# Mamba layer on one core: the gate's input products moved behind softplus, with a new table of places for the side work

## The chip, the cores and the metric

The kernel runs on one core of a Trainium2 chip. The metric is the device time of one execution in microseconds (us). Five engines work on their own instruction streams, each strictly in order, and wait for each other by semaphores: TensorE (PE), VectorE (DVE), ScalarE (ACT), GpSimd (POOL), and SyncE (SP), which only starts DMA transfers.

## The reference, cut to what matters

Two layers follow each other, each with a layernorm before and after and a residual; the second (a mixture-of-experts FFN with LoRA) is untouched. The first, for 16 sequences of 512 steps of 256 values:

```
xz = layernorm(x) @ W_in.T ; xc, z = split(xz)           # 512 channels each
xc = silu(causal_conv4(xc) + conv_b)
dt, B, C = split(xc @ W_x.T)                              # 64, 16, 16
delta = softplus(dt @ W_dt.T + b_dt)
h[t] = exp(delta * A)[t] * h[t-1] + (delta * B * xc)[t]   # 16 states for each channel
y = sum over states of h * C + Dp * xc
x = x + layernorm((y * silu(z)) @ W_out.T)
```

## The kernel before, in words

**Units.** The recurrence of one sequence is cut into 64 *units*: 16 states (n, called *turns*) by 4 channel chunks of 128 (i). A unit is one scan of 128 x 512 on VectorE (L634). Unit q = 4n + i is scanned with `da` (ScalarE's exp, L497) and `bx_ps[i]` (TensorE transposes `v` into it; `v` is made on GpSimd, four products for a turn, L363). Five units later (`behind`) TensorE transposes h back into `ht_ps` and the result, scaled by C, is added up: for the states in `SHARED` by ScalarE into `part` (L515), which a GpSimd-started accumulating DMA adds to `part_sum`, and for the others by VectorE into `y_acc` (L617, L620). So a unit in which VectorE adds is longer than one in which it only scans: with turns shared, units 5 to 12, 21 to 24, 33 to 36, 41 to 44, 49 to 52 and 57 to 60 hold a scan alone.

**Side work.** While sequence m is scanned, the same streams carry pieces of its neighbours, each put behind a unit by a table of numbers (`X_IN = (11, 15, ...)` means behind units 11, 15, ...): `prep(m+1)` (transposing the normalised x, the products with W_in for xc and z, four taps of the convolution on ScalarE and GpSimd, silu, the W_x products, softplus, delta, u and its transposes), `tail(m-1)` (transposing the sums into `side`, `y1` = y + Dp*xc on VectorE, the gate y1*silu(z) on GpSimd, the output products, statistics), `late(m-2)` and `residual(m-2)` (the last normalisation on VectorE, L605, and the addition of x on GpSimd, L340, always behind unit 8), `norm(m+2)`. The order inside an engine is therefore fixed: whoever waits holds back all that stands behind it on that engine.

**Waits that matter here.** All of `side` (two PSUM banks) is passed on by semaphores: a W_in product waits until ScalarE has copied the one before out of its bank. `v` of turn n has two buffers: it can be made once TensorE has used turn n-2, and TensorE's first transpose of turn n waits for all four of its products. The first scan of turn n waits for the last h transposes of turn n-2 (they stand at unit 4n on TensorE, behind the `bx` transposes of that unit). An h transpose into one of the two `ht_ps` banks waits until the one two before has been taken, by VectorE's addition or by ScalarE's scaled copy:

```
pe.wait_ge(scan_done, UNITS * m + DC * (n + 1))
if i >= 2:
    pe.wait_ge(*taken(m, n, i - 2))
```

GpSimd's residual holds back what follows it until VectorE has normalised all four pieces of o:

```
if q == 8:
    pool.wait_ge(yn_done, TT * (s + 1))
```

Silu needs another activation table than exp and ln, so ScalarE loads a table before and after it (L431, L434).

Of the kernel before, what the change touches and what calls it, by code (L numbers as in the profile page):

```python
# [95 lines left out]
def mamba_phase(nc, x, w, x2_dram, consts, stage, next_weights):  # L96
    ident, eps, one = consts
    with ExitStack() as ctx:
# [71 lines left out]
        conv_step = sem("conv_step")  # L170
        z_raw_ready = sem("z_raw_ready")
        xc_ready = sem("xc_ready")
        dtr_done = sem("dtr_done")
        bc_done = sem("bc_done")
        dt_raw_ready = sem("dt_raw_ready")
# [43 lines left out]

        PIECES = UNITS + 2  # L220

        XN_FLIP = (0, 1)
        ACC_FLIP = (6, 7, 8, 9)
        X_IN, Z_IN = ((11, 15, 18, 25), (21, 30, 32, 34))
        OUT = (20, 24, 28, 36, 37, 39, 40, 42)
        DT_IN = (43, 44, 45, 46)
        DT = (47, 50, 53, 54)
        BC_IN = (50, 51, 53, 54)
        U_FLIP = (55, 57, 59, 61)

        XN_COPY, IN_COPY = ((3, 4), 1)
        SILU, DT_COPY, BC_COPY = (38, 45, 54)
        SOFTPLUS = (48, 51, 53, 54)
        U_COPY = (54, 57, 59, 61)
        O_COPY = (37, 44)
        RSTD, RSTD2 = (37, 61)

        GATE = (9, 10, 13, 15)
        CONV = ((18, 19, 21), (22, 23, 24), (25, 26, 27), (30, 31, 32))

        Y1 = (6, 7, 8, 9)
        DELTA = (49, 53, 56, 58)
        STATS, NORM = ((30, 31, 32, 33), (39, 41, 42, 44))
        STATS2 = (42, 44, 49, 50)
        NORM2 = (1, 2, 3, 4)

        IN_ORDER = sorted(X_IN + Z_IN)

        def behind(m, q):

# [9 lines left out]
        def in_bank(s, at):  # L260

            return IN_ORDER.index(at) % 2 if isinstance(s, int) and s == 0 else 0

        def in_before(s, at, which):

            turns = 2 if isinstance(s, int) and s == 0 else 1
            return sum(a in which for a in IN_ORDER[:max(0, IN_ORDER.index(at) - turns + 1)])

        block = ctx.enter_context(nc.Block())

# [35 lines left out]
        def _(pool):  # L306
# [21 lines left out]
            def tail(s, par, q):  # L328
                if q in GATE:
                    c = GATE.index(q)  # L330
                    pool.wait_ge(u_tp, DC * up_to(s + 2))
                    pool.wait_ge(y1_done, DC * s + c + 1)
                    nc.gpsimd.tensor_tensor(g[:, c], y1[:, c], zs[:, par, c], ALU.mult).then_inc(g_done, 1)


# [55 lines left out]

        @block.scalar
        def _(act):
            def norm(s, q):
                if q == RSTD:

                    act.wait_ge(mv_done, TT * (s + 1))
                    nc.scalar.activation(lnv[:, :], mv[:, :, 1], ACT.Ln, bias=eps[:, 0:1]).then_inc(lnv_done, 1)
                    act.wait_ge(lnv_done, s + 1)
                    nc.scalar.activation(rstd[:, :], lnv[:, :], ACT.Exp, scale=-0.5).then_inc(rstd_done, 1)  # L400

            def prep(s, par, q):
# [6 lines left out]
                for c in range(DC):  # L409
                    if q == X_IN[c] + IN_COPY:  # L410

                        if begun(DC * (s - 2) + c + 1):
                            act.wait_ge(y1_done, DC * (s - 2) + c + 1)
                            act.wait_ge(u_ready, DC * (s - 1))
                        if begun(DC * s + c - 1):
                            act.wait_ge(conv_step, (TAPS - 1) * (DC * s + c - 1))
                        act.wait_ge(xin_done, DC * s + c + 1)
                        for k in range(TAPS - 1):
                            nc.scalar.activation(tap[:, c % 2, k], side[:, in_bank(s, X_IN[c])], ACT.Copy, scale=conv_w[:, c, k:k + 1])\
                                .then_inc(tap_step, 1)  # L420
                        nc.scalar.activation(xc[:, par, c], side[:, in_bank(s, X_IN[c])], ACT.Identity, bias=conv_b[:, c:c + 1],  # L421
                                             scale=conv_w[:, c, TAPS - 1:TAPS]).then_inc(tap_ready, 1)
                    if q == Z_IN[c] + IN_COPY:

                        if begun(DC * (s - 2) + c + 1):
                            act.wait_ge(g_done, DC * (s - 2) + c + 1)
                        act.wait_ge(zin_done, DC * s + c + 1)
                        nc.scalar.activation(zs[:, par, c], side[:, in_bank(s, Z_IN[c])], ACT.Copy).then_inc(z_raw_ready, 1)
# [88 lines left out]
            def main(m, par, edge):  # L517
                first, last = edge == 0, edge == SEQS - 1
                ahead = edge in (None, 0, 1)
                for n in range(NS):  # L520
                    for i in range(DC):

                        if n + 1 < NS:
                            decay(m, par, n + 1, i)
                        elif not last:
                            decay(m + 1, 1 - par, 0, i)
                        if DC * n + i >= DC + LAG or not first:
                            ms, t = behind(m, DC * n + i)
# [138 lines left out]
        def _(pe):  # L667
# [9 lines left out]
            def prep(s, par, q):  # L677
                if q in XN_FLIP:
                    k = XN_FLIP.index(q)
                    pe.wait_ge(xn_done, TT * (s + 1))  # L680
                    if begun(DC * s):
                        pe.wait_ge(u_t_ready, DC * s)
                    flip(side[:, k], [xs[:, j, k * P:(k + 1) * P] for j in range(TT)]).then_inc(xn_tp, 1)
                for c in range(DC):
                    for start, first_col, done in ((X_IN, 0, xin_done), (Z_IN, DI, zin_done)):
                        e = q - start[c]
                        if e == 0:
                            pe.wait_ge(xn_t_ready, MC * (s + 1))
                            if begun(DC * (s - 1)):
                                pe.wait_ge(y1_done, DC * (s - 1))  # L690
                            if begun(DC * s + in_before(s, q, X_IN)):
                                pe.wait_ge(tap_ready, DC * s + in_before(s, q, X_IN))
                            if begun(DC * s + in_before(s, q, Z_IN)):
                                pe.wait_ge(z_raw_ready, DC * s + in_before(s, q, Z_IN))
                        if e in range(MC):
                            cols = slice(first_col + c * P, first_col + (c + 1) * P)
                            last = mm(side[:, in_bank(s, start[c])], w_in[:, e, cols], xn_t[:, e], e == 0, e == MC - 1)
                            if e == MC - 1:
                                last.then_inc(done, 1)
                if q in DT_IN:  # L700
                    c = DT_IN.index(q)
                    pe.wait_ge(xc_ready, 2 * s + 1)
                    pe.wait_ge(z_raw_ready, DC * (s + 1))
# [29 lines left out]
            def tail(s, par, q):  # L733
                if q in ACC_FLIP:
# [2 lines left out]
                    pe.wait_ge(part_added, 16 * SUMS * (s + 1))  # L737
                    if c < 2:
                        pe.wait_ge(u_t_ready, DC * up_to(s + 2))
                        pe.wait_ge(xn_t_ready, MC * up_to(s + 3))  # L740
                    else:
                        pe.wait_ge(y1_done, DC * s + c - 1)
# [914 lines left out]
```

## Time and profile before

| what | value |
|---|---|
| median of 3 runs | 3286.78 us (3284.68 to 3290.34) |
| the profiled execution's own time | 3289.55 us, span 3287.7 us |
| busy: PE, DVE, ACT, POOL | 2951.4, 2625.3, 2035.7, 1855.0 us |
| granted TensorE clock, mean | 0.972 |
| scans (L634) | 1024, 1227.4 us busy, 165.5 us idle before them |
| Mamba part, FFN part | to about 1945 us, from there to the end |

Busy shares are averages over two quite different parts; only the first, Mamba part is touched. There the rows to read are what VectorE waited for ahead of its scans, and the timeline, which shows which engine was late. Idle time of ScalarE or GpSimd alone costs nothing unless something of theirs is late for VectorE.

### The profile page before, as it was taken

How to read it: one execution, taken by the hardware profiler on the slowest of the kernel's cores; microseconds unless marked ns; L12 is line 12 of the kernel's file. 1: busy time of each engine (PE TensorE's matmuls, PEld its weight loads, DVE VectorE, ACT ScalarE, POOL GpSimd, SP SyncE). 2: the span in 40 equal slices, each digit the busy share in tenths (PEclk: the TensorE clock that was granted, in tenths of full speed). 3: DMA queues.
4: the chain of work that ended last, by engine and by line, in shares of the span. 5: the costliest groups of instructions: out<-in, count | busy, mean ns of one | idle time of the engine just before them, and what ended most of it. 6: DMA issues, size and time to landing. Idle time of an engine off the chain costs nothing. (4 is left out here: it accounts for less than half of the span.)

```text
span 3287.7 us, 51828 instructions
## 1 busy us (share of the span) xinstructions
PE 2951.4 (90%) x17184; PEld 2338.3 (71%) x17184; DVE 2625.3 (80%) x3736; ACT 2035.7 (62%) x3310; POOL 1855.0 (56%) x1941
## 2 busy tenths in 40 slices
PE   5888988898898889889889748999999999999998
PEld 3666666667766666766666636888888888888886
DVE  1998898899899889889988965777777777777765
ACT  5877877787787787778778533444444444444443
POOL 3676667667567666756766522444444444444444
PEclk7999999999999999999999978999999999999999
DMA  1223233323333333322332330000000000000000
GB/s 38 57 65 83 54 71 71 71 65 72 71 65 72 71 65 71 71 65 62 68 78 52 76 116 13 20 20 20 20 20 20 20 20 20 20 20 20 27 14 20
DMA packets 67298, 161.38 MB, mean 49 GB/s; under 512 B 4128, under 2 KB 53536, under 8 KB 54240
## 3 DMA queue, kind: packets, MB, share of 16 engines
q0 software_dynamic: 13824, 100.67, 15.1%
q1 hardware_dynamic: 53216, 57.41, 5.5%
q8 instruction: 145, 2.38, 0.3%
q14 instruction: 113, 0.93, 0.1%
HBM read 40.62 MB, written 16.78 MB: 17 GB/s over the span
## 5 line engine op out<-in xcount | busy, mean ns | idle before, releaser
L634 DVE TENSOR_TENSOR_SCAN stage<-stage,bx_ps 128x512 f32<-128x512 f32 x1024 | 1227.4, 1209 | 165.5 <-PE ht_ps L674 100.2
L674 PE MATMUL ht_ps<-ident,stage 128*128 128x128 f32 x4096 | 640.9, 280 | 125.6 <-DVE y_acc L620 96.9
L1112 POOL TENSOR_TENSOR stage<-stage 128x512 f32<-128x512 f32 x256 | 335.9, 1312 | 731.8 <-DVE stage L1386 441.8
L674 PEld LDWEIGHTS bx_ps<-ident,stage 128*128 128x128 f32 x4096 | 492.3, 144 | 344.5 <-issue 172.7
L363 POOL TENSOR_SCALAR stage<-u_t,bc 128x512 f32<-128x512 f32 x1024 | 707.7, 792 | 49.8 <-PE bx_ps L674 38.0
L674 PE MATMUL bx_ps<-ident,stage 128*128 128x128 f32 x4096 | 641.0, 280 | 89.2 <-POOL stage L363 87.6
L497 ACT ACTIVATE stage<-delta,a_neg 128x512 f32<-128x512 f32 x1024 | 696.6, 718 | 24.1 <-DVE stage L634 23.5
L674 PEld LDWEIGHTS ht_ps<-ident,stage 128*128 128x128 f32 x4096 | 479.5, 144 | 177.8 <-DVE stage L634 131.5
L1392 DVE TENSOR_TENSOR f_a_parts<-stage,f_a_parts 128x512 fp32r<-128x512 f32 x256 | 245.9, 961 | 222.7 <-ACT f_a_parts L1193 222.6
L515 ACT ACTIVATE part<-ht_ps,bc 128x512 f32<-128x512 f32 x384 | 261.5, 681 | 183.4 <-PE ht_ps L674 178.5
L620 DVE SCALAR_TENSOR_TENSOR y_acc<-ht_ps,bc,y_acc 128x512 f32<-128x512 f32 x512 | 371.2, 725 | 1.2 <-PE ht_ps L674 1.0
L1193 ACT ACTIVATE f_a_parts<-stage 128x512 fp32r<-128x512 f32 x256 | 161.7, 631 | 261.8 <-DVE stage L1386 136.8
L669 PE MATMUL side<-xn_t,w_in 128*128 128x512 f32 x512 | 266.6, 606 | 17.6 <-ACT xc L421 14.8
L1187 ACT ACTIVATE stage<-gu_ps 128x512 f32<-128x512 f32 x256 | 153.1, 598 | 194.6 <-PE gu_ps L1431 118.9
L350 POOL DMA_DIRECT2D part_sum<-part x96 | 84.3, 878 | 334.1 <-ACT part L515 190.5
L316 POOL TENSOR_TENSOR xc<-xc,tap 128x511 f32<-128x511 f32 (+2 forms) x192 | 223.1, 1169 | 53.0 <-ACT xc L421 46.5
L1386 DVE TENSOR_TENSOR stage<-stage,gu_ps 128x512 f32<-128x512 f32 x256 | 175.2, 684 | 80.8 <-PE gu_ps L1431 60.8
L1114 POOL TENSOR_TENSOR stage<-stage 128x512 f32<-128x512 f32 x128 | 207.7, 1623 | 10.0
L1435 PEld LDWEIGHTS o_ps<-f_w_down,f_aw_parts 128*128 128x128 f32 x1536 | 201.0, 190 | 12.2 <-DVE f_aw_parts L1377 0.9
L1431 PE MATMUL z_ps<-f_a_parts,f_a 128*128 128x512 f32 x768 | 207.2, 405 | 2.2 <-DVE f_a_parts L1392 2.2
L1431 PE MATMUL gu_ps<-f_x_t,f_w_up 128*128 128x512 f32 x768 | 208.8, 407 | 0.3 <-ACT stage L1187 0.3
L1435 PE MATMUL o_ps<-f_w_down,f_aw_parts 128*128 128x256 f32 x1536 | 204.0, 282 | 0.2 <-DVE f_aw_parts L1377 0.2
(158 smaller groups left out, 4584.2 us busy)
## 6 DMA issues: line engine op xcount, KB each, us to landing
part_sum<-part POOLq DMA_DIRECT2D x96, 1024.0 KB, 7.0
stage<-x_between SPq DMA_DIRECT2D x32, 512.0 KB, 4.4
xs<-in_x SPq DMA_DIRECT2D x16, 512.0 KB, 3.8
xr<-in_x SPq DMA_DIRECT2D x16, 512.0 KB, 3.9
x_between<-xr SPq DMA_DIRECT2D x16, 512.0 KB, 2.9
out<-stage SPq DMA_DIRECT2D x16, 512.0 KB, 2.9
w_in<-in_w_in SPq DMA_DIRECT2D x1, 1024.0 KB, 5.9
stage<-in_w_gate SPq DMA_DIRECT2D x1, 1024.0 KB, 5.1
```

Of the source, the lines that this page charges most:

```text
L316: nc.gpsimd.tensor_tensor(xc[:, par, c, back:T], xc[:, par, c, back:T], tap[:, c % 2, TAPS - 1 - back, 0:T - back], ALU.add).then_inc(conv ...
L363: nc.gpsimd.tensor_scalar(v[:, n % 2, j], u_t[:, par, j], bc[:, par, j, n:n + 1], 1.0, ALU.mult, ALU.mult).then_inc(v_ready, 1)
L497: nc.scalar.activation(da[:, n % 2, i], delta[:, par, i], ACT.Exp, scale=a_neg[:, i, n:n + 1])\
L515: nc.scalar.activation(to, ht_ps[i % 2][:, :], ACT.Copy, scale=scale).then_inc(part_ready, 1)
L620: nc.vector.scalar_tensor_tensor(y_acc[:, i], ht_ps[i % 2][:, :], scale, y_acc[:, i], ALU.mult, ALU.add).then_inc(y_done, 1)
L634: nc.vector.tensor_tensor_scan(h[:, n % 2, i], da[:, n % 2, i], bx_ps[i][:, :], 0.0, ALU.mult, ALU.add).then_inc(scan_done, 1)
L669: return nc.tensor.matmul(out, lhs, rhs, start=start, stop=stop)
L674: last = nc.tensor.transpose(out[:, i * P:(i + 1) * P], b, ident[:, :])
L1112: nc.gpsimd.tensor_tensor(aw[:, k], a[:, k], rw_all[:, par, k], ALU.mult).then_inc(aw_step, 1)
L1392: nc.vector.tensor_tensor(a_parts[:, k, 1], a[:, k], a_parts[:, k, 0].bitcast(F32), ALU.subtract).then_inc(al_ready, 1)
L1431: return nc.tensor.matmul(out_, lhs, rhs, start=start, stop=stop)
L1435: return nc.tensor.matmul(out_, lhs, rhs, start=start, stop=True, skip_group_check=True)
```

## The change

The amount of work stays: the same products, copies, scans, additions (seven states on ScalarE as before) and transfers. What moves:

- The z products stand behind softplus (units 49 to 59 in place of 21 to 35), and silu(z) of a sequence is done together with silu(xc) of the next, at unit 28 (before: both of the same sequence at unit 38). Silu(xc), the W_x products and softplus come earlier.
- ScalarE takes states 6, 12 and 14 in place of 4, 11 and 13, so that scan-only units are now 5 to 12, 29 to 36, 41 to 44, 53 to 56 and 61 to 64 (64 is unit 0 of the next sequence).
- GpSimd's gate, convolution and delta pieces and its accumulating transfers get other places; the last transfer of a sequence is started in turn 0 of the next.
- All normalisations stay on VectorE, at other units: `NORM2` at 5 to 8 in place of 1 to 4. `residual` stays behind unit 8.

```
-SHARED = ((0, 1, 4, 7, 9, 11, 13), ...
+SHARED = ((0, 1, 6, 7, 9, 12, 14), ...
-SUM_AT = (3, 6, 9, 11, 13, 15)
+SUM_AT = (6, 9, 11, 12, 14, 16)
...
-        X_IN, Z_IN = ((11, 15, 18, 25), (21, 30, 32, 34))
+        X_IN, Z_IN = ((10, 13, 16, 20), (49, 52, 56, 58))
...
+            def gate_silu(s, par):
+                act.wait_ge(z_raw_ready, DC * (s + 1))
+                nc.scalar.activation(zs[:, par], zs[:, par], ACT.Silu).then_inc(zs_ready, 1)
...
                 if q == SILU:
                     act.wait_ge(conv_step, (TAPS - 1) * DC * (s + 1))
                     nc.scalar.activation(xc[:, par], xc[:, par], ACT.Silu).then_inc(xc_ready, 1)
-                    act.wait_ge(z_raw_ready, DC * (s + 1))
-                    nc.scalar.activation(zs[:, par], zs[:, par], ACT.Silu).then_inc(xc_ready, 1)
+                    if begun(s):
+                        gate_silu(s - 1, 1 - par)
...
+                    if e == 0:
+                        pe.wait_ge(relu_ready, DC * (s + 1))
+                        if begun(DC * s + c):
+                            pe.wait_ge(z_raw_ready, DC * s + c)
```

**GpSimd and VectorE at turns 2 to 5.** GpSimd before, from the `v` products of turns 0 to 2 (stage) on: residual (xr), two gate pieces (work_b), `v` of turn 3, two gate pieces, a transfer, `v` of turn 4, convolution pieces (xc):

```order
L363 TENSOR_SCALAR stage<-u_t,bc 128x512 x12
L340 TENSOR_TENSOR xr<-o,xr 128x1024
L333 TENSOR_TENSOR work_b<-work_a,zs 128x512 x2
L363 TENSOR_SCALAR stage<-u_t,bc 128x512 x4
L333 TENSOR_TENSOR work_b<-work_a,zs 128x512 x2
L350 DMA part_sum<-part 128x2048
L363 TENSOR_SCALAR stage<-u_t,bc 128x512 x4
L316 TENSOR_TENSOR xc<-xc,tap 128x511
L316 TENSOR_TENSOR xc<-xc,tap 128x510
L363 TENSOR_SCALAR stage<-u_t,bc 128x512 x4
```

GpSimd with the change, from `v` of turns 1 and 2 on:

```order
L362 TENSOR_SCALAR stage<-u_t,bc 128x512 x8
L339 TENSOR_TENSOR xr<-o,xr 128x1024
L332 TENSOR_TENSOR work_b<-work_a,zs 128x512
L362 TENSOR_SCALAR stage<-u_t,bc 128x512 x4
L332 TENSOR_TENSOR work_b<-work_a,zs 128x512 x3
L362 TENSOR_SCALAR stage<-u_t,bc 128x512 x4
L314 TENSOR_TENSOR xc<-xc,tap 128x511
L314 TENSOR_TENSOR xc<-xc,tap 128x510
L314 TENSOR_TENSOR xc<-xc,tap 128x509
L314 TENSOR_TENSOR xc<-xc,tap 128x511
L362 TENSOR_SCALAR stage<-u_t,bc 128x512 x4
```

One gate piece stands between the residual and `v` of turn 3, three between that and `v` of turn 4, and four convolution pieces follow each of the next two. On VectorE before, from the addition of unit 3 to the y1 of unit 7 (o is NORM2, work_a is y1):

```order
L620 SCALAR_TENSOR_TENSOR y_acc<-ht_ps,bc,y_acc 128x512
L605 TENSOR_SCALAR o<-o,mv,rstd 128x256
L634 SCALAR_TENSOR_TENSOR stage<-stage,bx_ps 128x512
L620 SCALAR_TENSOR_TENSOR y_acc<-ht_ps,bc,y_acc 128x512
L605 TENSOR_SCALAR o<-o,mv,rstd 128x256
L634 SCALAR_TENSOR_TENSOR stage<-stage,bx_ps 128x512 x2
L588 SCALAR_TENSOR_TENSOR work_a<-xc,d_skip,side 128x512
L634 SCALAR_TENSOR_TENSOR stage<-stage,bx_ps 128x512
L588 SCALAR_TENSOR_TENSOR work_a<-xc,d_skip,side 128x512
```

VectorE with the change, units 5 to 8:

```order
L640 SCALAR_TENSOR_TENSOR stage<-stage,bx_ps 128x512
L611 TENSOR_SCALAR o<-o,mv,rstd 128x256
L640 SCALAR_TENSOR_TENSOR stage<-stage,bx_ps 128x512
L594 SCALAR_TENSOR_TENSOR work_a<-xc,d_skip,side 128x512
L611 TENSOR_SCALAR o<-o,mv,rstd 128x256
L640 SCALAR_TENSOR_TENSOR stage<-stage,bx_ps 128x512
L594 SCALAR_TENSOR_TENSOR work_a<-xc,d_skip,side 128x512
L611 TENSOR_SCALAR o<-o,mv,rstd 128x256
L640 SCALAR_TENSOR_TENSOR stage<-stage,bx_ps 128x512
L594 SCALAR_TENSOR_TENSOR work_a<-xc,d_skip,side 128x512
L611 TENSOR_SCALAR o<-o,mv,rstd 128x256
```

The four normalisations that the residual waits for have moved from units 1 to 4 to units 5 to 8.

**ScalarE around silu.** Before, from unit 38 on (stage is exp for da, part a scaled copy):

```order
L497 ACTIVATE stage<-delta,a_neg 128x512 [waits scan_done]
L431 ACT_TABLE_LOAD
L431 ACTIVATE xc<-xc 128x2048 [waits conv_step]
L433 ACTIVATE zs<-zs 128x2048 [waits z_raw_ready]
L434 ACT_TABLE_LOAD
L497 ACTIVATE stage<-delta,a_neg 128x512 [waits scan_done] x3
L515 ACTIVATE part<-ht_ps,bc 128x512 [waits ht_done,part_added]
```

With the change, from unit 22 on:

```order
L486 ACTIVATE o<-side 128x512 [waits oproj_done,x2_ready,y_done]
L500 ACTIVATE stage<-delta,a_neg 128x512 [waits scan_done] x6
L434 ACT_TABLE_LOAD
L434 ACTIVATE xc<-xc 128x2048 [waits conv_step]
L395 ACTIVATE zs<-zs 128x2048 [waits z_raw_ready]
L437 ACT_TABLE_LOAD
L500 ACTIVATE stage<-delta,a_neg 128x512 [waits scan_done]
L518 ACTIVATE part<-ht_ps,bc 128x512 [waits ht_done,part_added]
L486 ACTIVATE o<-side 128x512 [waits oproj_done,x2_ready,y_done]
L500 ACTIVATE stage<-delta,a_neg 128x512 [waits scan_done]
L518 ACTIVATE part<-ht_ps,bc 128x512 [waits ht_done,part_added]
```

Silu now stands right ahead of the scaled copies of states 6 and 7 (units 29 to 36), with a copy of o among them, where before three exps alone came first.

**TensorE at units 21 to 24.** Before (bx_ps and ht_ps are the transposes, w_in here a z product):

```order
L674 MATMUL bx_ps1<-ident,stage0 128x128 x4
L674 MATMUL ht_ps0<-ident,stage2 128x128 x4
L669 MATMUL side<-xn_t,w_in 128x512
L674 MATMUL bx_ps2<-ident,stage0 128x128 x4
L674 MATMUL ht_ps1<-ident,stage2 128x128 x4
L669 MATMUL side<-xn_t,w_in 128x512
L674 MATMUL bx_ps3<-ident,stage0 128x128 x4
L674 MATMUL ht_ps0<-ident,stage2 128x128 x4
L674 MATMUL bx_ps0<-ident,stage0 128x128 x4
L674 MATMUL ht_ps1<-ident,stage2 128x128 x4
```

With the change, units 21 to 24:

```order
L680 MATMUL bx_ps1<-ident,stage0 128x128 x4
L680 MATMUL ht_ps0<-ident,stage2 128x128 x4
L675 MATMUL side<-xn_t,w_in 128x512
L680 MATMUL bx_ps2<-ident,stage0 128x128 x4
L680 MATMUL ht_ps1<-ident,stage2 128x128 x4
L675 MATMUL side<-w_out,work_b 128x256 x2
L680 MATMUL bx_ps3<-ident,stage0 128x128 x4
L680 MATMUL ht_ps0<-ident,stage2 128x128 x4
L675 MATMUL side<-w_out,work_b 128x256 x2
L680 MATMUL bx_ps0<-ident,stage0 128x128 x4
L680 MATMUL ht_ps1<-ident,stage2 128x128 x4
```

The products have not gone, but these units are now ones in which VectorE also adds.

## Rows read from the trace of the kernel before

**Rows 1.** Windows: busy us of PE, PEld, DVE, ACT, POOL; PEclk, DMA, GB/s.
```profile
185.00:1812.00 1627.00, 1433.72 (x9519) 1122.15 (x9517) 1472.44 (x1777) 1271.28 (x2043) 1108.43 (x1330) 0.98 0.32 68
```
**Rows 2.** The residual's line on GpSimd: durations, first and last start.
```profile
L340 POOL TENSOR_TENSOR xr<-o,xr x14: 2377/2394/2406, 310.9 to 1823.0; 128x1024 f32<-128x1024 f32 x14
```
**Rows 3.** Timeline of VectorE, units 4 to 7: start, duration, what, [idle before].
```profile
1006.19 0.40 DVE L605 TENSOR_SCALAR o<-o,mv,rstd 128x256 f32<-128x256 f32 x1
1006.50 2.32 DVE L634 TENSOR_TENSOR_SCAN stage<-stage,bx_ps 128x512 f32<-128x512 f32 x2
1008.75 0.72 DVE L588 SCALAR_TENSOR_TENSOR work_a<-xc,d_skip,side 128x512 f32<-128x512 f32 x1
1009.38 1.21 DVE L634 TENSOR_TENSOR_SCAN stage<-stage,bx_ps 128x512 f32<-128x512 f32 x1
```
**Rows 4.** Waits of 0 to 1900 us: total, times, longest.
```profile
POOL delta L324 <- ACT work_a L464: 120.6, 34, 13.8
DVE stage L634 <- PE ht_ps L674: 100.2, 86, 3.3
...
DVE stage L634 <- PE bx_ps L674: 61.8, 145, 1.2
POOL xr L340 <- DVE o L605: 61.1, 14, 4.5
```
**Rows 5.** Timeline of VectorE, units 21 and 25 of one sequence.
```profile
917.39 1.21 DVE L634 TENSOR_TENSOR_SCAN stage<-stage,bx_ps 128x512 f32<-128x512 f32 x1
...
923.42 1.22 DVE L634 TENSOR_TENSOR_SCAN stage<-stage,bx_ps 128x512 f32<-128x512 f32 x1 [0.18 <-PE bx_ps L674]
```
**Rows 6.** Timeline of VectorE, units 52, 55 and 60 of the same sequence.
```profile
974.10 2.33 DVE L634 TENSOR_TENSOR_SCAN stage<-stage,bx_ps 128x512 f32<-128x512 f32 x2 [1.95 <-PE ht_ps L674]
...
980.41 1.22 DVE L634 TENSOR_TENSOR_SCAN stage<-stage,bx_ps 128x512 f32<-128x512 f32 x1 [1.02 <-PE bx_ps L674]
...
989.78 2.33 DVE L634 TENSOR_TENSOR_SCAN stage<-stage,bx_ps 128x512 f32<-128x512 f32 x2 [2.38 <-PE ht_ps L674]
```
**Rows 7.** Timeline of TensorE at unit 60.
```profile
988.65 0.66 PE L674 MATMUL bx_ps<-ident,stage 128*128 128x128 f32 x4 [1.84 <-POOL stage L363]
```
**Rows 8.** Timeline of GpSimd, the v products of turn 15.
```profile
985.90 2.69 POOL L363 TENSOR_SCALAR stage<-u_t,bc 128x512 f32<-128x512 f32 x4
```
**Rows 9.** Timeline of GpSimd, turns 2 and 3 of a sequence.
```profile
1006.67 2.41 POOL L340 TENSOR_TENSOR xr<-o,xr 128x1024 f32<-128x1024 f32 x1 [4.47 <-DVE o L605]
...
1011.38 1.30 POOL L333 TENSOR_TENSOR work_b<-work_a,zs 128x512 f32<-128x512 f32 x1 [0.48 <-DVE work_a L588]
1012.63 2.71 POOL L363 TENSOR_SCALAR stage<-u_t,bc 128x512 f32<-128x512 f32 x4
```
**Rows 10.** Groups by line, GpSimd: busy, mean ns, idle before.
```profile
L316 POOL TENSOR_TENSOR xc<-xc,tap 128x511 f32<-128x511 f32 (+2 forms) x192 | 223.1, 1169 | 53.0 <-ACT xc L421 46.5
```
**Rows 11.** Timeline of ScalarE, units 38 to 41.
```profile
945.79 1.28 ACT L431 ACT_TABLE_LOAD   x1
947.08 1.91 ACT L431 ACTIVATE xc<-xc 128x2048 f32<-128x2048 f32 x1
...
950.83 1.28 ACT L434 ACT_TABLE_LOAD   x1
952.12 1.95 ACT L497 ACTIVATE stage<-delta,a_neg 128x512 f32<-128x512 f32 x3
953.97 0.67 ACT L515 ACTIVATE part<-ht_ps,bc 128x512 f32<-128x512 f32 x1
```
**Rows 12.** Timeline of TensorE at unit 60 of another sequence.
```profile
755.51 0.93 PE L674 MATMUL bx_ps<-ident,stage 128*128 128x128 f32 x4 [1.86 <-POOL stage L363]
```
**Rows 13.** Windows at two such waits, columns as in Rows 1.
```profile
755.80:759.20 3.40, 3.40 (x19) 3.40 (x18) 1.79 (x2) 2.23 (x5) 0.52 (x1) 0.50 0.02 5
...
986.00:989.50 3.50, 1.66 (x15) 1.36 (x14) 1.39 (x2) 3.50 (x7) 2.59 (x4) 1.00 0.00 0
```
**Rows 14.** DMA issues: KB each, us to landing.
```profile
part_sum<-part POOLq DMA_DIRECT2D x96, 1024.0 KB, 7.0
```

More of the change, by code:

```diff
@@ L220, in mamba_phase @@
         PIECES = UNITS + 2
-        XN_FLIP = (0, 1)
+        XN_FLIP = (1, 2)
         ACC_FLIP = (6, 7, 8, 9)
-        X_IN, Z_IN = ((11, 15, 18, 25), (21, 30, 32, 34))
[L225 to L239, printed above, removed]
-        Y1 = (6, 7, 8, 9)
[L242 to L247, printed above, removed]
+        X_IN, Z_IN = ((10, 13, 16, 20), (49, 52, 56, 58))
+        OUT = (18, 19, 22, 23, 25, 26, 27, 28)
+        DT_IN = (30, 31, 33, 35)
+        DT = (36, 39, 42, 45)
+        BC_IN = (37, 39, 40, 42)
+        U_FLIP = (45, 48, 51, 54)
+        XN_COPY, IN_COPY = ((4, 5), 1)
+        SILU, DT_COPY, BC_COPY = (28, 35, 43)
+        SOFTPLUS = (37, 40, 43, 46)
+        U_COPY = (45, 48, 50, 55)
+        O_COPY = (22, 29)
+        RSTD, RSTD2 = (46, 39)
+        GATE = (11, 12, 13, 15)
+        CONV = ((16, 17, 18), (19, 20, 21), (22, 23, 24), (26, 27, 28))
+        Y1 = (6, 7, 8, 9)
+        DELTA = (43, 46, 49, 52)
+        STATS, NORM = ((30, 33, 35, 37), (53, 55, 57, 62))
+        STATS2 = (27, 28, 31, 35)
+        NORM2 = (5, 6, 7, 8)
         def behind(m, q):
@@ L258, in taken, with x_bank, x_taken @@
             return y_done, YS * m + on_dve(n, i) + 1
[L260 to L267, printed above, removed]
+        def x_bank(s, c):
+            return c % 2 if s == 0 else 0
+        def x_taken(s, c):
+            return DC * s + max(0, c - 1 if s == 0 else c)
         block = ctx.enter_context(nc.Block())
@@ L418, in prep @@
                         for k in range(TAPS - 1):
-                            nc.scalar.activation(tap[:, c % 2, k], side[:, in_bank(s, X_IN[c])], ACT.Copy, scale=conv_w[:, c, k:k + 1])\
+                            nc.scalar.activation(tap[:, c % 2, k], side[:, x_bank(s, c)], ACT.Copy, scale=conv_w[:, c, k:k + 1])\
                                 .then_inc(tap_step, 1)
-                        nc.scalar.activation(xc[:, par, c], side[:, in_bank(s, X_IN[c])], ACT.Identity, bias=conv_b[:, c:c + 1],
+                        nc.scalar.activation(xc[:, par, c], side[:, x_bank(s, c)], ACT.Identity, bias=conv_b[:, c:c + 1],
                                              scale=conv_w[:, c, TAPS - 1:TAPS]).then_inc(tap_ready, 1)
@@ L427, in prep @@
                         act.wait_ge(zin_done, DC * s + c + 1)
-                        nc.scalar.activation(zs[:, par, c], side[:, in_bank(s, Z_IN[c])], ACT.Copy).then_inc(z_raw_ready, 1)
+                        nc.scalar.activation(zs[:, par, c], side[:, 0], ACT.Copy).then_inc(z_raw_ready, 1)
                 if q == SILU:
@@ L682, in prep @@
                         pe.wait_ge(u_t_ready, DC * s)
+                        pe.wait_ge(z_raw_ready, DC * s)
                     flip(side[:, k], [xs[:, j, k * P:(k + 1) * P] for j in range(TT)]).then_inc(xn_tp, 1)
                 for c in range(DC):
[L685 to L699, printed above, removed]
@@ new lines, in prep @@
+                    e = q - X_IN[c]
+                    if e == 0:
+                        pe.wait_ge(xn_t_ready, MC * (s + 1))
+                        if begun(DC * (s - 1)):
+                            pe.wait_ge(y1_done, DC * (s - 1))
+                        if begun(DC * s):
+                            pe.wait_ge(z_raw_ready, DC * s)
+                        if begun(x_taken(s, c)):
+                            pe.wait_ge(tap_ready, x_taken(s, c))
+                    if e in range(MC):
+                        last = mm(side[:, x_bank(s, c)], w_in[:, e, c * P:(c + 1) * P], xn_t[:, e], e == 0, e == MC - 1)
+                        if e == MC - 1:
+                            last.then_inc(xin_done, 1)
@@ new lines, in prep @@
+                    e = q - Z_IN[c]
+                    if e == 0:
+                        pe.wait_ge(relu_ready, DC * (s + 1))
+                        if begun(DC * s + c):
+                            pe.wait_ge(z_raw_ready, DC * s + c)
+                    if e in range(MC):
+                        last = mm(side[:, 0], w_in[:, e, DI + c * P:DI + (c + 1) * P], xn_t[:, e], e == 0, e == MC - 1)
+                        if e == MC - 1:
+                            last.then_inc(zin_done, 1)
```

11 lines of the change are left out of this document (8 added, 3 removed).

## The prediction

> **What bounds the kernel now.** Only the Mamba part changes, so I first asked for its windows: over 1627 us VectorE is busy 1472 and TensorE 1434, ScalarE 1271, GpSimd 1108 [rows 1]. No engine is full; VectorE comes first, and it loses time where another is late. From the first to the last residual in the loop there are 13 sequences: (1823.0 - 310.9) / 13 = 116.3 us each [rows 2].
>
> What would VectorE need alone? Start to start, two scans take 2.25 us, so 1.13 each; an addition after a scan adds 0.64; a normalisation 0.31 [rows 3]. A sequence has 36 units with an addition and 28 without, four y1, sixteen pieces of normalisation and statistics, and eight tiny aggregates that I put at 0.1: 36 x 1.77 + 28 x 1.13 + 4 x 0.64 + 16 x 0.31 + 0.8 = 103.7 us. So about 12.5 us of every 116.3 are waits. Of these the list of waits names 100.2 + 61.8 = 162 us in all, 10.8 for each of the first fifteen sequences, on TensorE's ht_ps and bx_ps [rows 4]; the rest are gaps too short to be listed. TensorE is the last link. The timeline tells why it is late:
>
> - Units 21 to 24 only scan on VectorE, while TensorE carries z and output products: 923.42 - 917.39 = 6.03 us for four scans worth 4.52 [rows 5]. 1.5 us.
> - Units 52 and 60 start 1.95 and 2.38 us late [rows 6]. There TensorE waited 1.84 us for `v` [rows 7], which GpSimd finished only at 988.59 [rows 8], because delta pieces had waited on that stream for softplus (120.6 us in total, [rows 4]). With gaps too short to show, 4.4 us.
> - The remaining 6.6 us are small: 1.02 us at unit 55 behind the paired W_x and W_dt products [rows 6], and the rest under 0.8 us each.
>
> **What the change takes away.** The z products move to units of which most also add: 1.5 us gone. Delta pieces stand where softplus is one turn earlier; I followed GpSimd through turns 10 to 15 with 2.7 us for `v` [rows 8] and found each `v` 1 to 3 us ahead of its transpose: 4.4 us gone. Of the 6.6 small ones the paired products only change places (36 to 46, again with scan-only units 41 to 44), but the z pieces at 33 to 35, the wait for o and the lag behind silu go: I take 3.0, with bounds 0 and 5. Sum 8.9 us for a full sequence.
>
> **What it adds.** (1) *Residual ahead of v of turn 3.* The four normalisations now end in unit 8. Before, the residual began 0.17 us after the scan that follows the normalisation (1006.67 against 1006.50, [rows 3, 9]). So with S(q) the start of unit q's scan: residual at S(9) + 0.17, 2.41 long, gate piece 1.25 to the next start, `v` 2.71 [rows 9]: `v` is ready at S(9) + 6.54. From the end of `v` to the scan that needed it passed 989.78 - 988.59 = 1.19 us [rows 6, 8], so S(12) is S(9) + 7.73. VectorE alone would be there at 1.77 + 1.13 + 1.13 = 4.03. Price 3.7 us. What hid the residual before was that it ran in units 5 and 6, two turns ahead. From below: if only the y1 that the W_in product waits for counted, 1.0.
>
> (2) *GpSimd stays behind to unit 24.* Turns 4 and 5 each hold four convolution pieces at 1.17 [rows 10] and a `v` at 2.68: 7.35 us, against 4 x 1.77 = 7.08 on VectorE. 2 x 0.27, price 0.5.
>
> (3) *Silu ahead of shared units.* Because of (1) and (2), the last convolution piece ends only at about S(28). From the start of silu(xc) to the first exp behind the second table load ScalarE needs 952.12 - 947.08 = 5.04 us [rows 11]; the first load stands ahead of the wait. Then come exp, scaled copy, a copy of o, exp, scaled copy (about 0.6 us each, the last to its end), 3.0 in all, for which the h transposes of units 31 and 32 wait in turn (two banks). After them 0.7 us to the scan: S(32) = S(28) + 8.7, where VectorE alone needs 6.4 (four scans, one addition, four small pieces). Price 2.3 us. It lies between 0, if GpSimd is on time (silu then starts some 3.3 us earlier), and 3.6, if the first load waits too (+1.28). Before, three exps came first and units 37 to 40 needed no scaled copy.
>
> On the loads a page speaks against the change. The profile shows the load at 945.79 take 1.28 us and the next activation start at 947.08, with no gap [rows 11]. The Trainium skill (ScalarE: Activation LUTs, What ACT_TABLE_LOAD costs) puts every switch at about 2.66 us, 1.28 of load and 1.38 of drain; by it (3) would be an estimated 1.4 us more for the load behind silu, 3.7. The trace has no such drain, and the sum goes by the trace.
>
> (4) *TensorE's clock.* In (1) and (3) TensorE stands idle for 2 to 3 us. After one such wait for `v`, of 1.86 us, the granted clock was 0.50 for 3.4 us; around another, of 1.84, it stayed 1.00 [rows 7, 12, 13]. At 0.50 (the 1.2 GHz level) it does 1.7 us less work. The old waits did this as well, so I book 0.5; bounds 0 and 3.4 (both waits, every time).
>
> *The last transfer* now starts in turn 0 and lands 7.0 us later [rows 14]: at about S(0) + 8 (the last scaled copy is done at about 1.0), against S(0) + 8.7 (a scan, four units of 1.77 and a transpose), when TensorE reaches the sums. Nothing, but each us more would cost one.
>
> **The sum.** Full sequences (2 to 14, thirteen): -8.9 + 3.7 + 0.5 + 2.3 + 0.5 = -1.9, so -25 us. Sequences 0 and 1 have no residual, hence no (1), (2), (3); they gain about 8 each: -16. The last has no side work but keeps (1): +3.7. Start-up: silu of z and half of the z products leave the chain before the first scan, -1.5. At the end the last transfer is waited for: 7.0 against about 5 us of other work, +2. Total -37; from the profiled execution's 3289.55, 3253. That execution is 2.8 us above the median of the runs, so on their scale 3250.
>
> **Rivals.**
> - *The new waits are hidden.* GpSimd would have to catch up ahead of `v` of turn 3, and then (3) goes too. For it: GpSimd is idle a third of the time [rows 1]. Against: it is strictly in order, and rows of before fix each step. It leaves some 1.0 + 0.5 per sequence of what is added: -7.4 x 13 - 16 + 1 = -111, 3176.
> - *Slower: TensorE's clock.* If both new waits bring the 0.50 level each time, it costs 3.4 per sequence at the place where TensorE is already last: units 12 and 13, and 31 to 36 with four W_x products. It turns the sum at 0.5 + 37 / 13 = 3.3 us per sequence; with a level that lasts twice as long (6.8) the sum is +45, 3332. For it: the half level after a wait of the same size [rows 13]. Against: the other such wait kept 1.00. [...]
> - *No change.* The small waits stay (0 for 3.0): the sum is +2, so 3289. For it: they come from paired products which are still there.
>
> **How the numbers follow.** Likeliest is the sum, 3250, chance 0.58, its own range 3215 to 3278. Hidden waits 0.13; slower 0.18; no change 0.11. Bounds of the terms, per sequence: from 8.9 + 2 taken away and 1.0 added, to 5.9 taken away and 3.7 + 0.5 + 3.6 + 3.4 added. That spans more than I believe at once. 3195 to 3300 leaves out most of the hidden case and half of the slower one, about 2 in 10. Within 0.2% (6.6 us) is about what this measurement cannot tell from no change. Faster 0.71, same 0.11, slower 0.18.
>
> **What would show it.** After: no wait over 1 us at units 52 and 60; GpSimd's xr starting just after the fourth normalisation in unit 8; the scan of unit 12 some 3 to 4 us late on bx_ps, with `v` as releaser; the scan of unit 32 some 2 us late on ht_ps, released by part; sequences near 114.4 us from residual to residual, and sequences 0 and 1 shorter by 8. Wrong would be: unit 12 on time (then 3176), or more half-clock stretches than before with matmuls at twice the length in units 12, 13 and 31 to 36 (then slower).

## The result, and the profile after

The changed kernel takes 3312.03 us, median of 4 runs (3310.48 to 3312.74), against 3285.98 us (3284.68 to 3290.34, 4 runs) before: a ratio of 1.0076, 95% interval 1.0059 to 1.0094. It is slower, where 3250 us, faster, was forecast.

Windows of the changed kernel over the fourteen sequences that [rows 1] shows of before, columns as there:

```profile
185.20:1823.00 1637.80, 1428.45 (x9520) 1115.43 (x9520) 1516.40 (x1778) 1266.94 (x2043) 1106.70 (x1329) 0.98 0.32 68
```

The stretch is some 11 us longer than in [rows 1], and VectorE is busy 44 us longer in it. So VectorE did not wait more: something it does has become longer. The list of waits agrees (0 to 1930 us; total us, times, longest):

```profile
POOL part_sum L349 <- ACT part L518: 304.7, 45, 11.4
...
POOL xr L339 <- DVE o L611: 121.5, 14, 9.1
...
DVE stage L640 <- PE ht_ps L680: 80.1, 54, 4.4
...
DVE stage L640 <- PE bx_ps L680: 40.5, 60, 1.1
```

The two waits ahead of the scans fell from 100.2 and 61.8 us [rows 4] to 80.1 and 40.5. GpSimd's waits rose, for parts (185.2 us before, to 1900 us) and for normalised o (61.1 us before, [rows 4]); they cost something only where a scan then waits for `v`. The groups of instructions name what grew, first before, then with the change (busy us, mean ns, idle before):

```profile
L579 DVE TENSOR_SCALAR xs<-xs,mv,rstd 128x256 f32<-128x256 f32 x64 | 28.3, 450 | 50.3 <-ACT rstd L400 50.3
...
L585 DVE TENSOR_SCALAR xs<-xs,mv,rstd 128x256 f32<-128x256 f32 x64 | 86.6, 1362 | 52.7 <-ACT rstd L403 52.7
```

and the same line by itself, again before and with the change, shows why the mean is so high (ns min/median/max):

```profile
L579 DVE TENSOR_SCALAR xs<-xs,mv,rstd x64: 379/398/1442, 14.7 to 1657.6; 128x256 f32<-128x256 f32 x64
...
L585 DVE TENSOR_SCALAR xs<-xs,mv,rstd x64: 380/392/4921, 15.2 to 1708.6; 128x256 f32<-128x256 f32 x64
```

With the change the sixty-four pieces have a median of 392 ns, but fourteen of them last 4.75 to 4.92 us: the third normalisation of the input (`NORM`, unit 57), once in every sequence in which the input of a later one is normalised. VectorE's timeline around one:

```profile
984.83 2.33 DVE L640 TENSOR_TENSOR_SCAN stage<-stage,bx_ps 128x512 f32<-128x512 f32 x2
987.07 0.73 DVE L626 SCALAR_TENSOR_TENSOR y_acc<-ht_ps,bc,y_acc 128x512 f32<-128x512 f32 x1
987.71 4.82 DVE L585 TENSOR_SCALAR xs<-xs,mv,rstd 128x256 f32<-128x256 f32 x1
992.45 1.21 DVE L640 TENSOR_TENSOR_SCAN stage<-stage,bx_ps 128x512 f32<-128x512 f32 x1
```

GpSimd in the same microseconds:

```profile
986.16 0.88 POOL L349 DMA_DIRECT2D part_sum<-part  x1 [6.99 <-ACT part L518]
986.82 5.56 POOL L362 TENSOR_SCALAR stage<-u_t,bc 128x512 f32<-128x512 f32 x8
```

GpSimd had waited 6.99 us for the parts of state 12, issued their transfer, and then ran eight `v` products (states 15 and 0) without a pause, 986.82 to 992.38. The normalisation began in them at 987.71 and ended at 992.53, 0.15 us after the last. In all fourteen cases such a run of eight, right behind a transfer, is under way, and the piece ends 0.15 us after the last product.

What the prediction had added is there too. VectorE at units 10 to 12 (the first row is unit 10):

```profile
1019.09 1.20 DVE L640 TENSOR_TENSOR_SCAN stage<-stage,bx_ps 128x512 f32<-128x512 f32 x1
1020.93 1.22 DVE L640 TENSOR_TENSOR_SCAN stage<-stage,bx_ps 128x512 f32<-128x512 f32 x1 [0.64 <-PE bx_ps L680]
1024.95 1.22 DVE L640 TENSOR_TENSOR_SCAN stage<-stage,bx_ps 128x512 f32<-128x512 f32 x1 [2.80 <-PE ht_ps L680]
```

and GpSimd's residual, gate piece and `v` that stand behind it:

```profile
1017.48 2.37 POOL L339 TENSOR_TENSOR xr<-o,xr 128x1024 f32<-128x1024 f32 x1 [8.86 <-DVE o L611]
1019.81 1.28 POOL L332 TENSOR_TENSOR work_b<-work_a,zs 128x512 f32<-128x512 f32 x1
1021.07 2.70 POOL L362 TENSOR_SCALAR stage<-u_t,bc 128x512 f32<-128x512 f32 x4
```

ScalarE from silu(xc) on, and VectorE's scan of unit 32 behind it:

```profile
1053.05 1.91 ACT L434 ACTIVATE xc<-xc 128x2048 f32<-128x2048 f32 x1 [2.48 <-POOL xc L314]
1054.87 1.89 ACT L395 ACTIVATE zs<-zs 128x2048 f32<-128x2048 f32 x1
1056.78 1.28 ACT L437 ACT_TABLE_LOAD   x1
1058.07 0.72 ACT L500 ACTIVATE stage<-delta,a_neg 128x512 f32<-128x512 f32 x1
```

```profile
1062.22 1.22 DVE L640 TENSOR_TENSOR_SCAN stage<-stage,bx_ps 128x512 f32<-128x512 f32 x1 [1.82 <-PE ht_ps L680]
```

### The profile page after: what moved, and what is told of

Its sections match the earlier page's. It is cut to its first block and busy times, and to the rows that moved or that the text cites. A ratio compares the mean times of both kernels' runs of the same rounds, so it can differ in the third digit from the quotient of the medians.

```text
span 3308.8 us, 51709 instructions
## 1 busy us (share of the span) xinstructions
PE 2944.3 (89%) x17184; PEld 2328.2 (70%) x17184; DVE 2670.9 (81%) x3736; ACT 2035.2 (62%) x3312; POOL 1853.4 (56%) x1941
## 5 line engine op out<-in xcount | busy, mean ns | idle before, releaser
L640 DVE TENSOR_TENSOR_SCAN stage<-stage,bx_ps 128x512 f32<-128x512 f32 x1024 | 1223.2, 1207 | 125.6 <-PE ht_ps L680 80.1
```

Of the source, the lines that this page charges most:

```text
L640: nc.vector.tensor_tensor_scan(h[:, n % 2, i], da[:, n % 2, i], bx_ps[i][:, :], 0.0, ALU.mult, ALU.add).then_inc(scan_done, 1)
```

## The experiments

**Theory.** While GpSimd runs a queue of products, VectorE's normalisation, which reads and writes SBUF, is held until the queue is done; fourteen times 4.82 - 0.39 = 4.43 us, 62 us, are then what turned the forecast gain into a loss. **Rivals:** the long record stands for something else that is late at that place; the place in VectorE's order makes it long; or the form of the instruction does.

Four first: the piece taken out of the run, the run taken away from the piece, a piece put into a run in the kernel before, and another shape of the piece.

*norm_out_of_burst*

```
-        STATS, NORM = ((30, 33, 35, 37), (53, 55, 57, 62))
+        STATS, NORM = ((30, 33, 35, 37), (53, 54, 55, 62))
```

> The changed kernel with the second and third normalisation of the input placed at units 54 and 55 in place of 55 and 57, where GpSimd waits. Theory (a normalisation issued while GpSimd runs a queue of products is held until the queue is done): the 14 pieces of 4.82 us become 0.38 us, 14 x 4.4 = 62 us come back, about 3250 us. Rival 1 (the 4.8 us at unit 57 stand for something else that is late there, which then shows as a wait at units 57 to 60): within 10 us of 3312. Rival 2 (part of it comes back): 3275 to 3295.

Measured: 3245.70 us (3242.42 to 3248.02), 0.9873 of before, interval 0.9859 to 0.9888. The line's row:

```profile
L585 DVE TENSOR_SCALAR xs<-xs,mv,rstd x64: 382/388/414, 15.1 to 1640.4; 128x256 f32<-128x256 f32 x64
```

No piece is long any more, and no wait takes its place: two numbers in one tuple were worth 66 us. Sequences take 112.7 us instead of 117.3. The likely source of the 4 us beyond the 62 is TensorE's clock. Behind each of the fourteen held pieces of the changed kernel TensorE first stood idle for 3.84 to 3.96 us and then had a stretch at the lower of its two levels, here 0.53 over 3.2 us (994.4 to 997.6); over the whole loop this run was granted 1.00 where the changed kernel was granted 0.98. That second part is read from the traces, not tried by itself.

*burst_moved*

```
-SUM_AT = (6, 9, 11, 12, 14, 16)
+SUM_AT = (6, 9, 11, 12, 15, 16)
```

> The changed kernel with GpSimd's fifth transfer behind the products of state 15 in place of those of state 14, so that the products of state 15 no longer queue behind it; the normalisation stays at unit 57. Theory (what holds the piece is the queue of products that runs just then): the piece at unit 57 is short or waits for the end of at most four products, 2.7 us, so 3250 to 3290 us, with the piece's duration again ending where products end. Rival (the place in VectorE's order makes the piece long): 4.8 us each time and 3312.

Measured: 3242.68 us (3242.22 to 3248.06), 0.9869 (0.9854 to 0.9883). That is a little below the 3250 to 3290 us expected. The piece stays at unit 57 and lasts 0.40 us, as GpSimd is idle then. So the place in VectorE's order is not the cause: that rival falls.

*piece_into_products*, on the kernel before

```
-        STATS, NORM = ((30, 31, 32, 33), (39, 41, 42, 44))
+        STATS, NORM = ((30, 31, 32, 33), (39, 41, 44, 62))
```

> The kernel before with its fourth normalisation of the input moved from unit 44 to unit 62, where GpSimd runs eight products of 0.68 us one after another; in these the records show each product end before the next begins, whereas those behind a transfer (0.9 us each) overlap. Theory A (the piece is held for the whole run of products whatever kind they are): it lasts about 3.5 us, 14 x 3.1 = +44 us, about 3330 us. Theory B (it is held to the end of one product, and for the whole run only when the products are queued behind a transfer): it lasts 0.4 to 1.1 us, and the time stays within 10 us of 3286. Rival (no holding at all): 0.38 us each.

Measured: 3290.34 us (3288.02 to 3293.62), 1.001 (1.000 to 1.002). GpSimd, and VectorE inside the same stretch:

```profile
296.59 5.40 POOL L363 TENSOR_SCALAR stage<-u_t,bc 128x512 f32<-128x512 f32 x8 [0.80 <-ACT u_t L472]
```

```profile
297.56 0.72 DVE L620 SCALAR_TENSOR_TENSOR y_acc<-ht_ps,bc,y_acc 128x512 f32<-128x512 f32 x1
298.21 0.56 DVE L579 TENSOR_SCALAR xs<-xs,mv,rstd 128x256 f32<-128x256 f32 x1
298.69 1.20 DVE L634 TENSOR_TENSOR_SCAN stage<-stage,bx_ps 128x512 f32<-128x512 f32 x1
```

Eight products in a row, and the piece was done after 0.56 us (0.56 to 0.75 in the loop), 0.15 us after the end of the product in which it began. Here GpSimd had been idle for 0.80 us between its last transfer and the products. So the theory as first put, that any run of products holds the piece, falls; theory B stands.

*third_piece_in_halves* (the third piece of the changed kernel as two of every second column)

```
...
+                        nc.vector.tensor_scalar(xs[:, j, 0::2], xs[:, j, 0::2], mv[:, j, 0:1], rstd[:, j:j + 1], ...)
+                        nc.vector.tensor_scalar(xs[:, j, 1::2], xs[:, j, 1::2], mv[:, j, 0:1], rstd[:, j:j + 1], ...)
...
```

> The changed kernel with the third normalisation at unit 57 written as two instructions of every second column, each of 128 elements a partition. Theory C (only the form with whole rows is held back by GpSimd's products): the two halves take 0.3 us each and the time falls by 14 x 4.2 = 59 us to about 3253. Theory D (any tensor_scalar from SBUF to SBUF is held): the first half lasts about 4.8 us, the second 0.3, and the time is 3312 to 3318.

Measured: 3317.69 us (3309.30 to 3323.88), 1.0091 (1.0072 to 1.0110). The first half is held, the second not:

```profile
L586 DVE TENSOR_SCALAR xs<-xs,mv,rstd x16: 345/4728/4821, 16.1 to 1704.0; 128x128 f32<-128x128 f32 x16
L588 DVE TENSOR_SCALAR xs<-xs,mv,rstd x16: 335/335/346, 16.4 to 1708.6; 128x128 f32<-128x128 f32 x16
```

Theory D. *third_piece_other_form* asked the same with another instruction:

```
...
+                        nc.vector.scalar_tensor_tensor(xs[:, j], xs[:, j], mv[:, j, 0:1], rstd[:, j:j + 1].to_broadcast([P, DM]), ...)
...
```

> The changed kernel with the third normalisation at unit 57 as a scalar_tensor_tensor with the reciprocal deviation as a second operand of one repeated column, in place of a tensor_scalar. Theory E (only the tensor_scalar is held while GpSimd runs its products): the piece lasts 0.4 to 0.5 us and the time is about 3250 us. Theory D (whatever reads and writes SBUF alone with two wide operands is held as well): 4.8 us and 3312 to 3318.

Measured: 3315.56 us (3310.66 to 3320.02), 1.0090 (1.0075 to 1.0105).

```profile
L586 DVE SCALAR_TENSOR_TENSOR xs<-xs,mv,rstd x16: 477/4952/5043, 15.8 to 1706.4; 128x256 f32<-128x256 f32 x16
```

Held as well: theory D again. What is not held the changed kernel's own trace shows. During products whose records overlap like those behind a transfer there ran, in whole or in part, 182 scans (median 1208 ns, without them 1209), 161 additions from PSUM (725 against 726) and 27 statistics (418 against 406). Scans and additions have an operand in PSUM, and a statistic writes only six values a partition; only the normalisations, which read and write 256 values a partition in SBUF, were long.

*small_op_between* tests theory B where the loss is: piece, transfer and products stay, and one tiny write is waited for between transfer and products.

```
...
                         nc.gpsimd.dma_start(part_sum[:, :, :], part[:, (SUMS * m + k) % 2], accum_op=ALU.add).then_inc(part_added, 16)
+                        if k == 4:
+                            nc.gpsimd.memset(spare, 0.0).then_inc(drained, 1)
+                            pool.wait_ge(drained, m + 1)
```

> The changed kernel, with the normalisation at unit 57 and the transfer of state 14 where they were; between that transfer and the eight products behind it GpSimd writes one column of an unused tile and waits for that write. Theory B (the products hold the piece because they were queued behind the transfer): the eight products are recorded at 0.68 us without overlap, the piece at unit 57 ends with one of them, at most 1.1 us, and the time is 3250 us. Rival A (any eight products behind a transfer hold it): 4 to 5 us each and 3305 to 3315 us.

Measured: 3244.65 us (3241.44 to 3248.52), 0.9876 (0.9861 to 0.9891). GpSimd and VectorE:

```profile
955.51 0.88 POOL L351 DMA_DIRECT2D part_sum<-part  x1 [7.03 <-ACT part L523]
956.43 0.09 POOL L353 MEMSET dt_all<- 32x1 f32 x1
956.76 5.39 POOL L367 TENSOR_SCALAR stage<-u_t,bc 128x512 f32<-128x512 f32 x8 [0.24 <-POOL dt_all L353]
```

```profile
957.06 0.54 DVE L590 TENSOR_SCALAR xs<-xs,mv,rstd 128x256 f32<-128x256 f32 x1
```

The same eight products behind the same transfer, and the piece takes 0.54 us. Nor was it the transfer itself: it is still on its way here (it lands at 962.44). What held the piece is not the number of products but that they were queued right behind the transfer and never let go between one and the next. All fourteen traces fit this: up to 1900 us, records of GpSimd that overlap the next by more than 0.1 us stand in an unbroken chain behind a transfer, and nowhere else.

The last six look at the terms that the prediction did have, and at two more places for a normalisation. All but *before_norm2_late* are built on *norm_out_of_burst*.

*residual_later*

```
-                if q == 8:
+                if q == 12:
                     pool.wait_ge(yn_done, TT * (s + 1))
...
```

> The run with the normalisations at 53, 54, 55 and 62 (3245.7 us), and GpSimd's residual sum placed at unit 12 (behind the products of state 3) in place of unit 8. Theory (the residual sum ahead of the products of state 3 costs the scans of units 11 and 12 0.64 + 2.80 us in a sequence): 3246 - 13 x 3.4 = 3202 us. Rival (GpSimd is then late with the products of state 4 instead, and the wait moves to unit 16): 3240 to 3246.

Measured: 3196.85 us (3194.32 to 3202.30), 0.9732 (0.9717 to 0.9746), the fastest of all. Sequences fall from 112.7 to 109.7 us. VectorE at units 10 to 12:

```profile
964.64 1.21 DVE L640 TENSOR_TENSOR_SCAN stage<-stage,bx_ps 128x512 f32<-128x512 f32 x1
966.49 1.22 DVE L640 TENSOR_TENSOR_SCAN stage<-stage,bx_ps 128x512 f32<-128x512 f32 x1 [0.64 <-PE bx_ps L680]
968.57 1.22 DVE L640 TENSOR_TENSOR_SCAN stage<-stage,bx_ps 128x512 f32<-128x512 f32 x1 [0.85 <-PE ht_ps L680]
```

2.80 us have become 0.85, and the gap ahead of unit 32 shrank from 1.82 to 0.65 us without a change there. Ahead of unit 14 0.65 us come back, as its scan now waits 0.56 us for ScalarE's exp. The 0.64 us ahead of unit 11 stayed, so it was not the residual's: TensorE's xc products, which stand ahead of the transposes for unit 11, wait for y1 of unit 9 and start 0.10 us after it with and without the move (1019.26 after 1019.16, 964.82 after 964.72).

*before_norm2_late*, on the kernel before

```
-        NORM2 = (1, 2, 3, 4)
+        NORM2 = (5, 6, 7, 8)
```

> The kernel before, with only the normalisations of the output moved from units 1 to 4 to units 5 to 8. Theory (the residual sum waits for the last of them and stands ahead of the products of state 3): those come 3 us late in every sequence from the third, 3286 + 13 x 3.0 = 3325 us, with a gap of 2 to 3 us ahead of the scan of unit 12. Rival (GpSimd has room there, and only the other moves made it late): 3280 to 3292.

Measured: 3379.21 us (3377.66 to 3381.54), 1.0283 (1.0266 to 1.0301): the mechanism, at more than twice the size.

```profile
1055.74 2.33 DVE L634 TENSOR_TENSOR_SCAN stage<-stage,bx_ps 128x512 f32<-128x512 f32 x2
1063.71 1.22 DVE L634 TENSOR_TENSOR_SCAN stage<-stage,bx_ps 128x512 f32<-128x512 f32 x1 [5.64 <-PE ht_ps L674]
```

The scan of unit 12 stands 9.73 us behind that of unit 9 here, and 7.63 with the change, for two reasons that the expectation left out. In the order of before, two gate products stand between the residual and the products of state 3, not one: 1.2 us more. And TensorE, idle for 4.68 us until those products came, was granted 0.50 from 1061 to 1064 us: four transposes of `v` and four of h took 1.11 and 1.06 us, where with the change, after 1.73 us of idling and at 1.00, they took 0.65 and 0.60. The change softened its own move by placing the gate pieces at 11, 12, 13 and 15.

*shared_state_5* (6 becomes 5 in the four rows of `SHARED`)

> The run with the normalisations at 53, 54, 55 and 62 (3245.7 us), with states 5 and 7 in place of 6 and 7 scaled by ScalarE, so that the two silu (unit 28) stand between two scaled states and not ahead of both. Theory (the gap of 1.81 us ahead of the scan of unit 32 and the half microsecond around it are the second silu standing ahead of scaled pieces): 3246 - 13 x 2.0 = 3220 us. Rival (ScalarE is as late whatever it scales, since it has no room around unit 28): 3240 to 3246.

Measured: 3237.55 us (3232.45 to 3240.47), 0.9848 (0.9832 to 0.9865), a gain of 0.5 us in a sequence and not 2.0. The wait of 1.8 us at unit 32 goes, but units 28 and 31 get waits of 1.38 and 0.28 us, and the steps between units 27 and 31 get longer. Nearer to the rival. *three_moves* put it together with the later residual:

> The changed kernel with the normalisations of the input at 53, 54, 55 and 62, the residual sum at unit 12, and states 5 and 7 scaled by ScalarE in place of 6 and 7. If what the last gave (0.5 us in a sequence) adds to the other two: 3190 us. Rival (with the residual sum later, GpSimd's convolution ends earlier and the silu is no longer late, so scaling state 5 only moves work to where it is in the way): 3197 to 3215.

Measured: 3204.16 us (3198.46 to 3207.67), 0.9751 (0.9736 to 0.9765): no better than *residual_later* alone, as the rival had it.

*norm2_early* asks whether another normalisation at another place is held, with eight products of states 1 and 2 behind a transfer there:

```
-        NORM2 = (5, 6, 7, 8)
+        NORM2 = (1, 2, 3, 4)
```

> The run with the normalisations of the input at 53, 54, 55 and 62 (3245.7 us), and those of the output placed at units 1 to 4, as before the change, in place of 5 to 8; at units 0 to 4 GpSimd now runs the eight products of states 1 and 2 behind a transfer. Theory (holding): the first of them lasts some 4 us, the others 0.4; the residual sum and with it the products of state 3 come about 2.5 us earlier, so 3246 + 13 x (4.1 - 2.5) = 3267 us. Rival (no holding outside unit 57): the wait of 3.4 us goes and nothing comes for it, 3202 us.

Measured: 3257.04 us (3252.56 to 3261.11), 0.9912 (0.9898 to 0.9927). One piece in each of fourteen sequences lasts 4.5 us (4.8 once), the rest 0.4. The other waits of a sequence are those of *residual_later* (0.64 and 0.85 us at units 11 and 12), and its length is 113.8 us against 109.7 there: the hold, 4.1 us, and nothing else. The expectation had given the earlier residual 2.5 us, and it was worth 3.0.

```profile
L611 DVE TENSOR_SCALAR o<-o,mv,rstd x64: 394/400/4787, 292.2 to 1903.9; 128x256 f32<-128x256 f32 x64
```

*residual_in_idle* tried to place the normalisations of o and the residual in GpSimd's long wait:

```
-        NORM2 = (5, 6, 7, 8)
+        NORM2 = (58, 59, 60, 61)
...
-                        if edge not in (0, 1):
-                            late(m - 2, DC * n + i)
+                        if not first:
+                            late(m - 1, DC * n + i)
...
-                if q == 8:
+                if q == 2:
...
```

> The run with the normalisations of the input at 53, 54, 55 and 62, with those of the output placed at units 58 to 61 of the sequence in which they were summed up, and the residual sum at unit 2 of the next, in the ten microseconds in which GpSimd waits for the transfer of state 16. Theory (the products of state 3 are then only behind one gate product, and the waits of 0.64, 0.85, 0.65 and 0.56 us that residual_later still has at units 11 to 14 go too): 3197 - 13 x 2.7 = 3162 us. Rival (those waits belong to the gate products, which stay): 3190 to 3200. Rival 2 (a normalisation at 58 to 61 meets GpSimd's products and is held for some microseconds): 3210 or more, with the piece's duration showing it.

Measured: 3248.89 us (3248.14 to 3251.96), 0.9885 (0.9869 to 0.9902). Rival 2: unit 58 lies in the same run of products and its piece lasts 2.70 to 2.79 us (3.63 once), and the residual sum, a single instruction, holds the piece at unit 62:

```profile
294.66 1.59 DVE L585 TENSOR_SCALAR xs<-xs,mv,rstd 128x256 f32<-128x256 f32 x1
```

GpSimd's residual there:

```profile
293.69 2.40 POOL L339 TENSOR_TENSOR xr<-o,xr 128x1024 f32<-128x1024 f32 x1 [5.85 <-DVE o L611]
```

It ends at 296.09 and the piece at 296.25. Units 11 to 14 are as long as in *residual_later*, so the waits that remained there are not the residual's.

## Why the prediction was wrong

The step that failed is one of the first part, in the sum for VectorE alone: sixteen pieces at 0.31 us each [rows 3], taken as the price of a piece wherever it stands. *What it adds* then has no term, and no reason for having none, for the four pieces that moved to units 53 to 62. One of these met GpSimd's run of products, and its record grew from 0.39 to 4.82 us: 14 x 4.43 = 62 us. With this alone undone the kernel takes 3245.7 us, where 3250 was forecast (a sum of -37 us; measured -40.8, or -47.0 span against span). That it lands so near is in part luck: about 1.7 us a sequence more went than was booked (10.1 for 8.9, and no clock term), some 22 us, and against it stand 4 us less from sequences 0 and 1, 1.5 at the start and 5 at the end. The other steps, in the order of the prediction:

- *Taken away, 8.9 us.* Right, and a little small. Sequences without the hold are 112.7 us against 116.3, 3.6 less, with 6.5 us added (the next three), so 10.1 went; this is the remainder of a sum, not measured by itself. The waits at units 52 and 60 [rows 6] have gone.
- *(1) Residual, 3.7.* Measured 3.6 over VectorE alone (0.7 ahead of unit 11, 2.9 ahead of unit 12). The chain is the one worked out: last o at 1016.99 to 1017.39, residual, one gate piece, `v` ready at 1023.77, scan at 1024.95 (the wait is listed under ht_ps, whose transposes stand behind those of `v`). But not all of it is the residual's: in *residual_later* units 10 and 11 still take 1.7 us more than VectorE alone, behind the products that wait for y1, for which the prediction had 1.0 as its bound from below. Taking the residual away was worth 1.95 us there, and 3.0 in a sequence.
- *(2) GpSimd behind, 0.5.* Measured 0.6 at units 19 and 23.
- *(3) Silu, 2.3.* Measured 2.3: silu(xc) waited 2.48 us for the last convolution piece, and scan 32 stands 8.66 us behind scan 28 (8.7 forecast). That (1) causes most of it, as the text said, *residual_later* shows: there the four units take 7.0 us, 0.6 more than VectorE alone. No drain is seen at the load behind silu: silu(zs) ends at 1056.76, the load starts at 1056.78 and takes 1.28, and the exp starts at 1058.07, where the Trainium skill (ScalarE: Activation LUTs, What ACT_TABLE_LOAD costs) gives a switch a drain besides; here too the trace decides against it.
- *(4) Clock, 0.5.* Not there: at 1.00 from 1021 to 1028, at the new wait. The rival that was to make the kernel slower through the clock is thus not what happened, though the kernel did become slower. The lower level appeared behind the held piece instead, and at this very wait in *before_norm2_late*, where it is longer.
- *First sequences, start and end.* Sequences 0 and 1 gained 5.5 and 6.5 us without the hold, not 8 each; the start nothing in place of 1.5. The end cost 6.8 us up to the first FFN transposes in the changed kernel, against 5.7 forecast: TensorE waits 5.5 us there for the last transfer. In *norm_out_of_burst* the same stretch cost 10.7 us; why is open.

What I could have read: the line of the normalisations had a maximum of 1442 ns and a median of 398 in the kernel before. The place is 138.90 us, at the end of a run of GpSimd's products behind a transfer, recorded at 0.9 us each; the piece ends 0.15 us after the last. The prediction took one timeline row for the price and left the spread aside. And GpSimd's order with the change has a transfer with eight products behind it; the prediction followed when these were ready, not who else was using SBUF.

The Trainium skill (SBUF — State Buffer, SBUF: two separate sides) has the rule: VectorE and GpSimd share a pair of SBUF ports that one of them holds for a whole instruction while the other is blocked, when VectorE works in a mode that uses both its ports, or with two SBUF inputs while GpSimd reads SBUF. The runs agree with it as to which instructions are held, though none shows the mode in which one ran: a tensor_scalar from SBUF and a scalar_tensor_tensor with two SBUF inputs are held (4.8 and 5.0 us), scans and additions with an operand in PSUM are not. Where they differ is the length. It is one instruction in *residual_in_idle* (1.59 us, to the end of the sum) and in *piece_into_products* (0.56), but the whole run of eight, 4.8 us, where the products were queued behind a transfer. Why such products do not let go between two is open; the records show only that each then starts before the one before has ended, and that a waited-for write in between ends it.

## What to carry to other kernels

The price of an instruction belongs to its place too: before an SBUF-to-SBUF instruction of VectorE is moved at "no cost", look at what GpSimd does there, above all right behind a transfer that it issues, and look at the maximum of such a line in the trace, not only at its mean. If it can't be moved away, a tiny waited-for instruction between the transfer and the products freed it here for 0.09 us of GpSimd's work and some 0.6 us of delay. And in an in-order queue the late step is what the next products pay for: placing one sum behind the products in place of ahead of them was worth 49 us.

## What was unexpected of the hardware

- A normalisation of 0.39 us took 4.82 us beside eight queued GpSimd products, and 0.54 us beside the same eight after a waited-for write of 0.09 us.
- The products' records tell the two kinds apart: 0.68 to 0.72 us each in the run of *small_op_between* that lets the piece in, 0.88 to 0.97 us and overlapping in the run of the changed kernel that doesn't; the pace, one in 0.67 us, is the same.
- A held piece of VectorE was followed by 3.85 us of idle TensorE and then by the lower clock, 0.53 granted over 3.2 us, for the matmuls that came after it.
